# Mixing matrix of a linear attention formed per head through the 64-row inner dimension, with two moves in the order of work

## What was changed

`GK` now holds G WkT for all heads (two matmuls of 512 columns with the transposed key weights, scaled in the copy); `Z` holds for each head the 64 rows of GK_h^T BV_h (16 matmuls of 128 columns, each 64 output partitions wide, the two heads of a pair in the two halves of a bank); `mix` then adds eight matmuls of 128 columns, Wq_c^T Z_c over two heads each. The transposed key weights are made once at the start by eight transposes on TensorE and two copies on ScalarE. AT stays, since the bias rows use it. In the order of work, the statistics of the first norm and its application both move into the expert loop of the period before, with the GpSimd step ahead of the fourth `weigh`; and the projections of batch t+1 move ahead of key units 2 and 3.

```diff
         s_rows = ctx.enter_context(nc.semaphore("s_rows"))
+        s_turn = ctx.enter_context(nc.semaphore("s_turn"))
         s_pad = ctx.enter_context(nc.semaphore("s_pad"))
...
         G = sb("G", [P, P])
-        PG = sb("PG", [P, H1, P])
+        GK, Z = sb("GK", [P, H1 * D1]), sb("Z_s", [P, C1, P])
+        WkT = sb("WkT_s", [P, H1 * D1])
         M = sb("M", [P, P])
...
         SV_SCALES = SV_SUMS + 2
-        SA_BV, SA_AT = 1 + 4, 1 + 8
+        SA_FREE, SA_AT = 1 + 6, 1 + 10
...
-            def weigh(b):
+            def weigh(b, nxt2):
...
                 for c in range(EC):
+                    if nxt2 and c == 3:
+                        norm("l1", b + 3)
                     have(pool, "m_b", b, c)
...
                 if stage2:
-                    weigh(t - 1)
-                if nxt2:
-                    norm("l1", t + 2)
+                    weigh(t - 1, nxt2)
...
                 have(act, "m_ps", b - 1)
-                nc.scalar.activation(PG[:, 4 * k:4 * k + 4, :].rearrange("p h j -> p (h j)"), F[1 - k % 2][:, :],
-                                     ACT.Copy).then_inc(sem["p_sb"], 1)
+                half = slice(4 * P * (k % 2), 4 * P * (k % 2) + 4 * P)
+                dst = GK[:, half] if k < 2 else Z[:, :, :].rearrange("p c j -> p (c j)")[:, half]
+                nc.scalar.activation(dst, F[1 - k % 2][:, :], ACT.Copy, scale=SCALE1 if k < 2 else 1.0)\
+                    .then_inc(sem["p_sb"], 1)
...
                                          scale=SCALE1 if k < 4 else 1.0).then_inc(s_seta, 1)
+
+            def turned_keys():
+
+                act.wait_ge(s_turn, 1)
+                for half in range(2):
+                    nc.scalar.activation(WkT[:, 4 * P * half:4 * P * half + 4 * P], product_banks(0)[half][:, :], ACT.Copy)\
+                        .then_inc(s_seta, 1)
...
             proj(1)
+            turned_keys()
             split_mid(1)
...
                     have(pe, "p_sb", b, k - 2)
-                pe.matmul(F[1 - k % 2][:, :], G[:, :], BV[:, 4 * k:4 * k + 4, :], start=True, stop=True)\
-                    .then_inc(sem["p_ps"], 1)
+                bank = F[1 - k % 2]
+                if k < 2:
+                    last = pe.matmul(bank[:, :], G[:, :], WkT[:, 4 * P * k:4 * P * k + 4 * P], start=True, stop=True)
+                else:
+                    for i in range(4):
+                        for odd in range(2):
+                            h = 8 * (k - 2) + 2 * i + odd
+                            last = pe.matmul(bank[D1 * odd:D1 * odd + D1, P * i:P * i + P], GK[:, D1 * h:D1 * h + D1],
+                                             BV[:, h, :], start=True, stop=True, skip_group_check=True)
+                last.then_inc(sem["p_ps"], 1)
...
                     have(pe, "m_b", b - 1)
-                for h in range(first, last):
-                    pe.matmul(MB[0][:, 0:P], AT[:, h, :], PG[:, h, :], start=(h == 0), stop=False)
-                if last == H1:
+                for c in range(first, last):
+                    pe.matmul(MB[0][:, 0:P], Wq[:, c, :], Z[:, c, :], start=(c == 0), stop=False)
+                if last == C1:
                     if isinstance(b, int) and b == 0:
...
+            def setup_turned_keys():
+
+                pe.wait_ge(s_seta, SA_FREE)
+                for c in range(C1):
+                    last = pe.transpose(product_banks(0)[c // 4][:, P * (c % 4):P * (c % 4) + P], Wk[:, c, :], ident[:, :])
+                last.then_inc(s_turn, 1)
+
             def setup_scales():
...
                     ffn_in(t - 1)
-                    mix(t - 1, 0, 2)
+                    mix(t - 1, 0, 1)
                     ffn_up(t - 1)
-                    mix(t - 1, 2, 5)
+                    mix(t - 1, 1, 3)
                 if nxt:
...
                 if stage2:
-                    mix(t - 1, 5, 8)
+                    mix(t - 1, 3, 4)
                 if stage1:
...
                 if stage2:
-                    mix(t - 1, 8, 12)
+                    mix(t - 1, 4, 6)
+                if nxt:
+                    qk_proj(t + 1)
                 if stage1:
...
                         key_scores(t, k)
-                if nxt:
-                    qk_proj(t + 1)
-                if stage1:
                     values(t, 0)
...
                 if stage2:
-                    mix(t - 1, 12, H1)
+                    mix(t - 1, 6, C1)
                 if nxt:
...
             qk_proj(1)
+            setup_turned_keys()
             first_iteration()
...
             def iteration(t, stage1=True, stage2=True, nxt=True, nxt2=True, second=False):
-                if nxt:
-                    front_apply(t + 1)
                 if stage2:
...
                             row_max(t + 1, c - 1)
+                    if nxt2:
+                        front(t + 2)
                     for c in range(AHEAD, MC):
...
                             row_max(t + 1, c - 1)
+                        if nxt2 and c == MC - 2:
+                            front_apply(t + 2)
                         if stage1 and c == AHEAD:
...
                     max_parts(t + 1)
-                if nxt2:
-                    front(t + 2)
                 if stage2:
...
                 front(2)
+                front_apply(2)
```

## The computation

```python
x = x + window_attention(layernorm(x), ctx)      # 16 heads of 8, softmax over a window
x = x + bit_linear_ffn(layernorm(x))
# third step: 16 heads of 64, no softmax
q = proj(query, Wq, bq); k = proj(key, Wk, bk); v = proj(value, Wv, bv)
scores = jnp.einsum('bhqd,bhkd->bhqk', q, k) * scale
attn_out = jnp.einsum('bhqk,bhkd->bhqd', scores, v)
x = x + attn_out.transpose(0, 2, 1, 3).reshape(B, S, h * d) @ Wo + bo
x = x + mixture_of_experts(layernorm(x))
```

## Baseline

| | |
|---|---|
| median of 3 runs | 439.54 us (436.98 to 441.72) |
| profiled execution: own time, span | 437.01 us, 435.2 us |
| busy: PE, DVE, ACT, POOL | 382.3 (88%), 300.2 (69%), 198.6 (46%), 115.2 us (26%) |
| `mix`, L926: 128 matmuls of 128 columns | 36.3 us busy |
| G BV, L917: 32 matmuls of 512 columns | 33.0 us busy |
| 255.00 to 300.60 us, one period of 45.60 us | PE busy 43.50, DVE 34.56, ACT 23.40, POOL 12.83; granted PE clock 1.00 |

### Its profile

One profiled execution on the slowest core, in us unless ns is written; L12 is line 12 of the kernel. 1 busy time (PEld: TensorE's weight loads), 2 busy tenths in 40 slices (PEclk: granted clock), 3 DMA queues, 4 the chain that ended last, 5 costly groups with the idle time before them and its releaser, 6 DMA issues.

```text
span 435.2 us, 14077 instructions
## 1 busy us (share of the span) xinstructions
PE 382.3 (88%) x5404; PEld 289.4 (67%) x5404; DVE 300.2 (69%) x1031; ACT 198.6 (46%) x400; POOL 115.2 (26%) x185
## 2 busy tenths in 40 slices
PE   0967996999999899989999999999999998793587
PEld 0843775776877577757786677658766866593466
DVE  4852566878777877778776877787777777656451
ACT  4423411843574357443754356434843464353024
POOL 3522013321512250325022322323221402050205
PEclk9985899999999999999999999999999999896579
DMA  7434272051016100610043002410070000000000
GB/s 254 102 55 153 67 153 106 21 103 36 2 29 110 36 4 20 109 39 0 14 90 62 1 14 64 53 36 14 24 105 1 2 14 3 2 14 0 0 2 12
DMA packets 20526, 20.94 MB, mean 48 GB/s; under 512 B 3852, under 2 KB 18444, under 8 KB 19724
## 3 DMA queue, kind: packets, MB, share of 16 engines
q1 hardware_dynamic: 19820, 17.89, 18.6%
q10 hardware_dynamic: 672, 2.59, 2.0%
HBM read 16.09 MB, written 4.24 MB: 47 GB/s over the span
## 4 chain that ended last, share of the span: by engine, by line
PE 48%; issue 19%; DVE 17%; POOL 6%; ACT 4%; DMA 3%; DVEq 2%; SPq 1%; POOLq 0%; ACTq 0%
PE A L822 5%; PE A L819 4%; PE M L926 4%; PE O L841 4%; PE M L841 3%; PE F L1001 3%; PE F L917 2%; POOL l_rs_s L443 2%; DVE l_xn_s L1244 2%; PE M L969 2%; PE M L970 2%; DMA bo_s<-in_bo 2%; PE F L882 2%; DVE mx L1269 2%; POOL inter L472 2%
## 5 line engine op out<-in xcount | busy, mean ns | idle before, releaser
L472 POOL TENSOR_TENSOR inter<-inter,cbs 128x256 f32<-128x256 f32 x64 | 44.4, 725 | 86.6 <-ACT cbs L628 85.7
L440 POOL TENSOR_TENSOR l_ve_s<-l_mv_s,eps 128x2 f32<-128x2 f32 x32 | 6.3, 196 | 143.1 <-DVE l_mv_s L1239 143.1
L555 ACT ACTIVATE PT<-A 128x512 f32<-128x512 f32 x64 | 36.9, 593 | 15.7 <-PE A L822 15.3
L1001 PE MATMUL F<-md_s,inter 128*128 128x128 f32 x288 | 42.7, 283 | 0.5 <-POOL inter L472 0.5
L1269 DVE TENSOR_REDUCE mx<-A 128x4 f32<-128x384 f32 x64 | 35.3, 553 | 9.5 <-PE A L799 9.1
L1001 PEld LDWEIGHTS F<-md_s,inter 128*128 128x128 f32 x288 | 37.5, 191 | 4.9 <-POOL inter L472 2.9
L1244 DVE TENSOR_SCALAR l_xn_s<-x_s,l_mv_s,l_rs_s 128x128 f32<-128x128 f32 x64 | 25.4, 439 | 18.1 <-POOL l_rs_s L443 18.1
L621 ACT ACTIVATE ga<-M 128x256 f32<-128x256 f32 x48 | 18.4, 382 | 39.5 <-PE M L970 39.5
L926 PE MATMUL M<-PG,AT 128*128 128x128 f32 x256 | 36.3, 283 | 0.0
L917 PE MATMUL F<-BV,G 128*128 128x512 f32 x64 | 33.0, 597 | 0.0
L969 PE MATMUL M<-x4T,mg_s 128*128 128x256 f32 x96 | 32.6, 423 | 0.0
(11 more groups left out here) (244 smaller groups left out, 859.1 us busy)
## 6 DMA issues: line engine op xcount, KB each, us to landing
K<-kd SPq DMA_DIRECT2D x21, 160.0 KB, 4.2
Q<-qd SPq DMA_DIRECT2D x24, 128.0 KB, 5.0
qd<-parts_s SPq DMA_DIRECT2D x24, 64.0 KB, 1.5
kd<-parts_s SPq DMA_DIRECT2D x24, 64.0 KB, 1.6
x_s<-in_x SPq DMA_DIRECT2D x8, 128.0 KB, 2.1
ctxT_s<-in_ctxT SPq DMA_DIRECT2D x8, 128.0 KB, 2.1
ctxn<-in_ctx SPq DMA_DIRECT2D x8, 128.0 KB, 2.1
ctx_all<-in_ctxT SPq DMA_DIRECT2D x1, 1024.0 KB, 7.6
```

The lines of the kernel that those rows point to most:

```text
L472: pool.tensor_tensor(inter[:, c, :], inter[:, c, :], cbs[:, c % 4, :], ALU.mult)\
L555: nc.scalar.activation(PT[:, n % 2, 8 * (k % 2):8 * (k % 2) + 8, :].rearrange("p h q -> p (h q)"), A[k % 2][:, :], ACT.Exp).then_inc(sem[" ...
L1001: last = pe.matmul(Y[:, P * t:P * t + P], inter[:, c, P * t:P * t + P], md[:, c, :], start=(c == 0 and t == 0), stop=(c == MC - 1), skip_g ...
```

## Measured

New time over old: 0.9898, so faster.

The changed kernel takes 433.63 us (median of 16 runs, 431.92 to 437.54) where the kernel before, beside it, took 438.02 us: ratio 0.9898, 95% interval 0.9877 to 0.9920. The profiled execution spans 432.2 us, where before it was 435.2.

A forecast was written before the change was run, and what follows sets the result against it. TensorE was taken to bound the kernel on average, with in-order gaps. The terms summed as 439.5 - 6 (periods) + 1.5 (start) = 435.0 us, most likely a little lower: 434.5 us predicted, between 428 and 440.

The forecast's parts named there:

- TensorE's saving: Full period on TensorE: eight of 16 mix matmuls removed and a 0.24 us wait closed, up to about 2.0 us a period.
- The first chain: VectorE's last gate, after ScalarE's tanh, up to the FFN's transposes: about 0.75 us earlier by earlier norm and shorter mix.
- The later half of the mix: Mix matmuls that filled the wait for the third norm: their 0.45 us mostly becomes a wait.
- The projections in front of key unit 2: Next batch's projections, moved ahead on TensorE: they hold back the move toward the FFN's transposes; no size given.
- The two halves: 64-wide column halves of Z overlap, narrow matmuls cost no more; otherwise 1.8 us more a period, 444 us (slower: 0.12).
- 6 us less for the periods: Whole program: 1.0 us saved over each of six periods, as only part of TensorE's 2.0 us was expected.
- The wait ahead of the front: TensorE's wait ahead of the front's transposes: the earlier norm closes it, 0.24 us.
- the last stretch of the program: The last period, like the first, waits on VectorE and gives little.
- The start: Start of the program: eight added transposes (eight such matmuls took 2.05 us) and two copies cost 1.5 us.

## Review

### Why the prediction was right, and where its sum was off

**Main cause.** The change made the kernel 1.0% faster (438.0 to 433.6 us) mainly because the first step of the next batch's front, two transposes on TensorE, starts 0.85 us sooner in each full period (2.57 to 1.72 us after its beginning). ScalarE copies these transposes before it takes the convolution's centre taps, the exponentials and the tanhs, and TensorE waits for those later; so the whole period follows and shrinks by 0.80 us. About half comes from the norm taken a period ahead: alone it moved the front by 0.41 us and the period by 0.47 us. The other half comes from two mix matmuls that no longer stand ahead of the front, one before and one behind the FFN's up projection: with the norm early, the shorter mix moved the front by another 0.45 us (2 x 0.22) and the period by 0.45 us; the moved projections gave 0.12 us back. VectorE's FFN input, which needs the up projection, did not start sooner for it (1.47 and 1.45 us after the period's beginning), so it is the front's place that counts. The mixing matrix alone, with the norm where it was, left the period at 45.59 us of 45.60 and the time at 1.0047 of before (0.9990 to 1.0105): the front then waits for VectorE all the same. With the front moved past two more mix matmuls, the same work in another order, the period lost a further 0.30 us. The four full periods make 3.25 us of the 5.2 us by which all periods of the two traces shrank.

**TensorE's saving counts only in part.** The prediction gave TensorE a gain of 2.0 us a period and expected about half to show, since VectorE and ScalarE bound the stretch up to the FFN's transposes. Right: TensorE's busy time fell by 1.45 us a period (1.8 us of mix less, 0.3 us of narrow matmuls more), and 0.80 us showed. New waits stand where it said that other engines bound TensorE, 0.98 us ahead of the FFN's transposes and 0.28 us ahead of the third norm's. What it did not name is the link that decides which of the removed matmuls count, ScalarE's copy of the front's transposes ahead of the taps.

**The first chain moves ahead by 0.75 us.** Measured: the FFN's transposes start at 8.62 us of the period instead of 9.41, so 0.79 us. The prediction did not say how its 0.75 us was made up; measured, 0.46 us came with the earlier norm and 0.45 with the shorter mix on top of it, and the moved projections took 0.12 back. That the tanh on ScalarE sets these transposes in the changed kernel was tested: with the second tanh ahead of two exponentials the FFN's transposes started at 7.99 us, the period fell to 44.20 us and the time to 427.6 us (ratio 0.9753, 0.9665 to 0.9840).

**The later half of the mix buys little.** Right, and less than little: from the FFN's down projection to the third norm's transposes it is 3.92 us before and 3.91 after.

**The projections in front of key unit 2, the third of eight pieces of the attention's scores on TensorE, hold the chain back.** Right, by 0.12 us a period (44.68 without the move, 44.80 with it), too small for the times to show (434.5 and 433.6 us, intervals overlap). By the traces the cost comes through a DMA: in the full periods key unit 0 waits 0.20 us for its row maxima and starts at 2.51 us, and the projections leave no gap ahead of key unit 2 to take that up. In the second period key unit 0 started at 2.39 us without a wait, and the FFN's transposes came at 8.50 us with the move and 8.51 without.

**The two halves run side by side.** Right: eight narrow matmuls, four pairs of halves, take 1.02 us where the one wide matmul that they replace took 0.86, a fifth more and not double. The extra 0.3 us a period falls into later waits of TensorE: that for the next norm shrank from 0.84 to 0.68 us, one for the row maxima from 0.90 to 0.53. The Trainium skill, page "TensorEngine Tiling (Array Packing)", section "When to Use Tiling", states that a stationary operand of 64 columns allows two column tiles; this trace agrees, by the same 1.02 us.

**Steps that were mis-sized.** The forecast was 6 us less for the periods and 1.5 us more for the start. The wait ahead of the front was counted as the 0.24 us of idle time that the timeline showed; taken away alone it moved the front by 0.41 us and the period by 0.47 us. Ahead of a wait the timeline shows the end of the last matmul, but without the wait the next one would have started before that end: 0.83 us long, three mix matmuls let their successor start after 0.67 us. And 1.0 us was counted for each of six periods, where the third to the sixth gave 0.77 to 0.90 us, the second only 0.22 and the seventh 0.59; the last stretch of the program, counted as nothing, gave 0.96 us. That goes with the shorter mix: the stretch takes 45.34 to 45.76 us in the five kernels that have it and 46.36 and 46.43 us in the two with the old one, so where no next batch is in work, removed matmuls do count. The errors cancel: 6 us forecast, 5.2 us found. That the time came within 1 us of the 434.5 us forecast is partly luck: the half of TensorE's gain that should show was a judgement, and the terms erred in both directions.

**The start.** Forecast at 1.5 us. The transposes take 1.40 us on TensorE, and the first full stage began at 72.89 us instead of 70.69. But 1.14 us of that stood ahead of the transposes, where the projections of the next batch already started late (36.17 us instead of 35.03). From these projections to the first full period it is 35.66 us in the kernel before and 35.56 us with the earlier norm alone; with the transposes it is 35.35 to 35.38 us in four kernels and 36.72 us in the changed one. So in four traces of five the transposes cost nothing on balance, and the 1.5 us is not borne out. The clock goes with it: in both traces without the transposes it was granted at 0.50 from 36 to 47 us; in the changed kernel's it was 1.00 from 40 to 42 us and then 0.50 from 43 to 49, in two of the other four 1.00 from 40 to 41, 0.50 from 43 to 45 and 1.00 again from 46 us on. That the transposes raised the clock, and why it stayed low longer in the one trace, is not shown.

### What to carry to other kernels

When several engines run their instructions in order and hand each other work, price a removed matmul by what stands behind it: here only work ahead of the instruction that another engine waited for shortened the period, and the rest opened waits. Look for the first hand-over of the period (here two transposes, then a copy) and move it forward before removing work elsewhere; reordering it past two matmuls gave 0.30 us of 44.68, and reordering two ScalarE steps 0.60 us, both without any work removed. The idle time shown ahead of a matmul can be less than the wait costs: 0.24 us shown, 0.41 us gained at that point.

### What the hardware showed unexpectedly

In some periods TensorE's granted clock fell behind the waits that the shorter work opened. With the mixing matrix alone two of the periods took 47.14 and 47.13 us instead of 45.59. One of them in the trace (window: us, busy us of PE, PEld, DVE, ACT, POOL, granted clock, DMA share, GB/s):

```profile
214.00:218.00 4.00, 3.33 (x33) 2.29 (x32) 2.91 (x7) 2.08 (x6) 0.70 (x1) 1.00 0.13 37
218.00:222.00 4.00, 3.15 (x22) 2.10 (x22) 3.21 (x8) 3.41 (x7) 0.00 (x0) 0.73 0.00 0
222.00:226.00 4.00, 4.00 (x92) 2.93 (x90) 1.77 (x4) 2.00 (x5) 1.15 (x1) 0.84 0.11 33
```

Behind the two new waits of 0.61 and 0.92 us the granted clock averages 0.73 and 0.84; in windows of 1 us it is 0.50 from 220 to 223 us, which is 1.2 instead of 2.4 GHz, and the period pays 1.5 us. The same two waits stood in the full periods of 45.59 and 45.53 us of that trace, where the clock stayed at 1.00. The same fall, longer, came in the period that begins near 70 us, where TensorE waits about 3 us for the front's norm. In the kernel without the moved projections, the wait and then the clock (window: us, busy us of PE, granted clock, DMA share, GB/s):

```profile
75.27 0.44 PE L774 MATMUL M<-ident,l_xn_s 128*128 128x128 f32 x2 [3.02 <-DVE l_xn_s L1272]
```

```profile
75.00:80.00 5.00, 4.73 (x36) 0.60 0.00 0
80.00:85.00 5.00, 5.00 (x78) 0.50 0.07 20
85.00:90.00 5.00, 5.00 (x104) 0.87 0.07 21
```

The same windows of the whole change, whose wait ended at 77.78 us:

```profile
80.00:85.00 5.00, 4.10 (x94) 1.00 0.00 1
85.00:90.00 5.00, 5.00 (x139) 1.00 0.19 55
```

Without the moved projections that period took 50.99 us; in the whole change, with the same wait of 3.02 us but the clock at 1.00, it took 47.50 us. The fall came in the traces of all four other kernels with the shorter mix (waits of 3.02 to 3.47 us), not in that of the whole change, and in neither of the two kernels with the old mix, where the wait was 2.57 and 2.58 us. So a wait of one length went with periods 3.5 us apart; why it did in one execution and not in another stays open. The Trainium skill, page "TensorE: Matmul & The Clock Gate", section "What's actually happening", states that the array's clock is held low by default and released by activity; the traces agree as far as the fall follows the waits, at 0.50 of the full clock, though not every such wait was followed by one.
